# Attention scores on two row halves of the array, masks off TensorE, and PV in four column groups

**Profile.** One profiled execution on the slowest core, in us unless ns is written; L12 is line 12 of the kernel. 1 busy time (PEld: TensorE's weight loads), 2 busy tenths in 40 slices (PEclk: granted clock), 3 DMA queues, 4 the chain that ended last, 5 costly groups with the idle time before them and its releaser, 6 DMA issues. The chain is left out here.

```text
span 3058.6 us, 59817 instructions
## 1 busy us (share of the span) xinstructions
PE 2683.0 (88%) x17048; PEld 1981.6 (65%) x17048; DVE 1908.3 (62%) x3913; ACT 1524.8 (50%) x3397; POOL 466.0 (15%) x417
## 2 busy tenths in 40 slices
PE   6699999999999999957785677699999999999980
PEld 5555555555555555536663536588899999999970
DVE  5576666666666666636765373543357777777763
ACT  3256665666666666634443120232356777767750
POOL 0100000000000000006766254370000000000007
PEclk9789999999999999978896798599999999999995
DMA  4511111111111111010000201430126655666635
GB/s 157 157 22 23 22 22 22 22 25 27 23 22 22 22 22 22 11 54 14 14 7 6 27 0 38 163 112 14 58 90 200 204 197 190 194 199 205 195 123 153
DMA packets 147123, 237.08 MB, mean 78 GB/s; under 512 B 14184, under 2 KB 82808, under 8 KB 143760
## 3 DMA queue, kind: packets, MB, share of 16 engines
q1 hardware_dynamic: 125856, 204.27, 23.4%
q0 software_dynamic: 6144, 16.79, 1.7%
q10 hardware_dynamic: 14960, 14.42, 1.4%
HBM read 174.56 MB, written 49.81 MB: 73 GB/s over the span
## 5 line engine op out<-in xcount | busy, mean ns | idle before, releaser
L587 DVE TENSOR_REDUCE maxes<-ps_m 128x1 f32<-128x512 f32 (+3 forms) x1280 | 732.7, 601 | 384.3 <-PE ps_m L694 197.5
L651 ACT ACTIVATE probs<-ps_s 128x512 f32<-128x512 f32 (+1 forms) x1280 | 644.9, 549 | 447.3 <-PE ps_s L711 217.2
L711 PE MATMUL ps_s<-q_stack,k_stack 128*128 128x512 f32 (+1 forms) x1280 | 550.4, 434 | 4.8 <-ACT probs L651 4.6
L691 PE MATMUL ps_m<-k_stack,q_stack 96*128 96x512 f32 (+3 forms) x1280 | 513.9, 406 | 25.5 <-DMA k_stack<-q_k_hi 25.1
L711 PEld LDWEIGHTS ps_s<-q_stack,k_stack 128*128 128x128 f32 x1280 | 245.8, 192 | 295.8 <-ACT probs L651 254.6
L727 PE MATMUL ps_o<-probs,v_stack 128*32 128x512 f32 (+1 forms) x2560 | 339.2, 562 | 0.5 <-ACT probs L651 0.5
L1984 ACT ACTIVATE moe_silu<-ex_ps_g 128x256 f32<-128x256 f32 (+3 forms) x376 | 158.0, 420 | 317.9 <-PE ex_ps_u L142 188.1
L691 PEld LDWEIGHTS ps_m<-k_stack,q_stack 96*128 96x128 f32 x1280 | 253.6, 198 | 49.8 <-issue 25.3
L140 PE MATMUL ex_ps_y<-moe_dnh,moe_hh 128*128 128x256 f32 (+1 forms) x880 | 271.2, 308 | 0.0
L1934 DVE TENSOR_TENSOR moe_h<-moe_silu,ex_ps_u 128x256 f32<-128x256 f32 (+1 forms) x329 | 153.3, 466 | 157.0 <-ACT moe_silu L1984 153.6
L141 PE MATMUL ex_ps_y<-moe_dnl,moe_hh 128*128 128x256 f32 (+1 forms) x880 | 248.3, 282 | 0.0
(11 more groups left out here) (240 smaller groups left out, 5360.7 us busy)
## 6 DMA issues: line engine op xcount, KB each, us to landing
moe_up<-in_w_up SPq DMA_DIRECT2D x80, 768.0 KB, 6.8
moe_up<-in_w_up SPq DMA_DIRECT2D x40, 512.0 KB, 7.0
moe_dn<-in_w_down SPq DMA_DIRECT2D x40, 512.0 KB, 3.8
moe_dn<-in_w_down SPq DMA_DIRECT2D x40, 384.0 KB, 3.2
slots_in<-moe_zero SPq DMA_DIRECT2D x39, 256.0 KB, 2.1
moe_rows<-slots_in SPq DMA_DIRECT2D x39, 256.0 KB, 6.1
slots_out<-moe_y ACTq DMA_DIRECT2D x39, 256.0 KB, 6.9
q_k_hi<-qkh SPq DMA_DIRECT2D x8, 1024.0 KB, 4.2
```

The source lines that it names most:

```text
L587: dve.reduce_max(maxes[:, i, c:c + 1], ps_m[:, (u + x) % 3, 0:w], AX.X).then_inc(max_used, PER_MAX)
L651: act.activation(probs[:, t % (2 * TPC), q0:], ps_s[:, (u + t) % 3, q0:], ACT.Exp, scale=SCALE)\
L691: mm = pe.matmul(ps_m[:, (u + x) % 3, 0:w], q_st[u][0:MROW, i * P:(i + 1) * P], k_st[u][0:MROW, c * CT:c * CT + w], start=True, stop=not d ...
L711: mm = pe.matmul(out[:, q0:], k_st[u][:, kt * P:(kt + 1) * P], q_st[u][:, c * CT + q0:(c + 1) * CT], start=True, stop=diag < 0)
```

**Starting point.**

- median of 3 executions: 3061.22 us (3058.17 to 3062.31)
- the profiled execution: 3060.48 us, span 3058.6 us
- granted TensorE clock, mean of the span: 0.929
- busy: TensorE, VectorE, ScalarE, GpSimd: 2683.0, 1908.3, 1524.8, 466.0 us
- the attention's first score to its last exp: about 144 to 1340 us
- 120 to 700 us: TensorE, VectorE, ScalarE busy: 554.25, 382.01, 329.09 us

**Task.**

```
qkv = (x @ qkv_w + qkv_b).reshape(b, s, 3, h, hd)
q, k, v = (qkv[:, :, 0], qkv[:, :, 1], qkv[:, :, 2])
logits = jnp.einsum('bqhd,bkhd->bhqk', q, k)
causal_mask = jnp.triu(jnp.ones((s, s), bool), 1)
logits = jnp.where(causal_mask, -jnp.inf, logits) * scale
att = jax.nn.softmax(logits, axis=-1)
out = jnp.einsum('bhqk,bkhd->bqhd', att, v).reshape(b, s, d)
```

**Change tried.** The scores' stacks lose their padding: two heads share a pair of stack tiles, one on partitions 0 to 49, the other on 64 to 113, so that the two kinds of scores, which are of neighbouring heads, contract over different 64-row halves of the array. The mask matmuls are gone. For the maximum, VectorE adds the mask in the instruction that takes it (the diagonal tiles only); for the probabilities, GpSimd sets the entries of future keys to zero after the exponential, once for the four diagonal tiles of a chunk. PV covers two key tiles at a time, with the 512 queries cut in two halves of 256, so that two tiles x two halves fill the four column groups; the sums then need half as many matmuls, each with 36 columns instead of 18. Reading the turned maxima and the copies of PV's result move to later places within their engines' order, and the loops over heads are unrolled.

```diff
+TILES_OF = [(c, kt, max(kt - c * TPC, 0) * P) for c in range(4) for kt in range((c + 1) * TPC)]
...
+        def home(n):
+            return n // 2 % 2, HALF * (n % 2)
...
+                def drop_future_keys(n, c):
+                    at = CHUNK_END[c] * TPC % (2 * TPC) * CT
+                    pool.wait_ge(p_ready, n * NT + (CHUNK_END[c] + 1) * TPC + START)
+                    diagonal = probs[:, at:at + TPC * (CT + P)].rearrange("p (j w) -> p j w", w=CT + P)[:, :, 0:P]
+                    pool.affine_select(diagonal, diagonal, pattern=[[0, TPC], [1, P]], base=0, channel_multiplier=-1,
+                                       compare_op=ALU.is_ge, fill=0.0).then_inc(p_masked, 1)
...
+                def maximum(n, x):
                     i, c, w = MAXES[x]
                     dve.wait_ge(max_ps, n * NT + x + 1 + START)
-                    dve.reduce_max(maxes[:, i, c:c + 1], ps_m[:, (u + x) % 3, 0:w], AX.X).then_inc(max_used, PER_MAX)
+                    if (i + 1) * P == c * CT + w:
+                        if n * (SEQ // P) + i >= 2:
+                            dve.wait_ge(max_used, n * NT + MAXES_WITH_DIAGONAL[i - 2] + (1 if i >= 2 else 1 - NT) + START)
+                        dve.tensor_tensor_reduce(max_out[:, i % 2, 0:w], ps_m[:, (n + x) % 3, 0:w],
+                                                 g.const[:, C_MASK + CT - w:C_MASK + CT], 1.0, -3e38, ALU.add, ALU.max,
+                                                 maxes[:, i, c:c + 1]).then_inc(max_used, 1)
+                    else:
+                        dve.reduce_max(maxes[:, i, c:c + 1], ps_m[:, (n + x) % 3, 0:w], AX.X).then_inc(max_used, 1)
...
-                    mm = pe.matmul(ps_m[:, (u + x) % 3, 0:w], q_st[u][0:MROW, i * P:(i + 1) * P],
-                                   k_st[u][0:MROW, c * CT:c * CT + w], start=True, stop=not diagonal)
-                    if diagonal:
-                        mm = pe.matmul(ps_m[:, (u + x) % 3, w - P:w], g.ident_bf[:, :], g.mask_bf[:, 0:P],
-                                       start=False, stop=True)
-                    mm.then_inc(max_ps, 1)
+                    pe.matmul(ps_m[:, (n + x) % 3, 0:w], q_st[u][at:at + STACK, i * P:(i + 1) * P],
+                              k_st[u][at:at + STACK, c * CT:c * CT + w], start=True, stop=True).then_inc(max_ps, 1)
...
+                    pe.matmul(ps_s[:, (n + t) % 3, q0:], k_st[u][at:at + SCORED, kt * P:(kt + 1) * P],
+                              q_st[u][at:at + SCORED, c * CT + q0:(c + 1) * CT], start=True, stop=True).then_inc(s_ps, 1)
...
+                def times_v(n, q, half):
+                    c, first, _ = TILES_OF[q * TPC]
+                    if q in CHUNK_END:
+                        pe.wait_ge(p_masked, n * 4 + c + 1 + START)
+                    else:
+                        pe.wait_ge(p_ready, n * NT + q * TPC + 2 * half + 2 + START)
+                    if first == 0 and half == 0:
+                        pe.wait_ge(o_copied, n * 4 + c + START)
+                    for t in range(q * TPC + 2 * half, q * TPC + 2 * half + 2):
                         c, kt, q0 = TILES_OF[t]
-                        r = 32 * (kt % TPC)
-                        mm = pe.matmul(ps_o[r:r + 32, q0:], v_st[u][:, kt, :], probs[:, t % (2 * TPC), q0:],
-                                       start=kt < TPC, stop=kt >= c * TPC, tile_position=(0, r))
+                        at = t % (2 * TPC) * CT
+                        for side in range(2):
+                            lo, hi = max(q0, side * WIDE), (side + 1) * WIDE
+                            if lo < hi:
+                                r = 32 * (2 * side + kt % 2)
+                                mm = pe.matmul(ps_o[r:r + 32, lo - side * WIDE:], v_st[n % 3][:, kt, :],
+                                               probs[:, at + lo:at + hi], start=kt < 2,
+                                               stop=kt >= c * TPC + 2 * side, tile_position=(0, r))
                     mm.then_inc(pv_done, 1)
...
                     for q in range(GROUPS):
                         for r in range(TPC):
...
+                            if before:
+                                scores(n - 1, q * TPC + r)
+                            if now:
+                                scores_for_max(n, q * TPC + r)
+                            if r % 2 and q and before:
+                                times_v(n - 1, q - 1, r // 2)
+                            if r % 2 and q == 0 and old:
+                                times_v(n - 2, GROUPS - 1, r // 2)
```

More of the change, by code:

```diff
@@ L28 @@
 C_IDENT = 0
-C_MASK_QK = 128
-C_MASK_KQ = 256
-C_SEL = 512
+C_MASK = 128
+C_SEL = 640
 SELW = 18
[L33 to L42, removed]
+C_NEG_TAU = 712
+C_TAU_MASK = 716
+C_STEP = 748
+C_SAME_S = 780
+C_SAME_G = 796
+C_UPPER = 804
+C_LEFT = 932
+C_LIMITS = 940
+C_TILE = 956
+C_END = 996
 def host_constants():
@@ L49, in host_constants @@
     c[:, C_IDENT:C_IDENT + P] = np.eye(P)
[L50 to L54, removed]
+    c[:, C_MASK + CT - P:C_MASK + CT] = np.where(i[None, :] > i[:, None], MASKED, 0)
+    for side in range(2):
+        for j in range(HD + 1):
+            c[(i // HALF == side) & (i % 32 == j), C_SEL + side * SELW + j] = 1
+            c[(i // HALF == side) & (i % HALF == j if side == 0 else i % 32 == j), C_SEL + (2 + side) * SELW + j] = 1
     tau, s = i // NSTATE, i % NSTATE
@@ L411, in _ @@
                 in_pairs(pe, step)
-TILES_OF = [(c, kt, 0 if kt < c * TPC + 2 else CT // 2) for c in range(4) for kt in range((c + 1) * TPC)]
+TILES_OF = [(c, kt, max(kt - c * TPC, 0) * P) for c in range(4) for kt in range((c + 1) * TPC)]
 MAXES = [(i, c, min(CT, (i + 1) * P - c * CT)) for i in range(SEQ // P) for c in range(i // TPC + 1)]
+MAXES_WITH_DIAGONAL = [MAXES.index((i, i // TPC, (i % TPC + 1) * P)) for i in range(SEQ // P)]
 NT = len(TILES_OF)
@@ L426 @@
 TURN_AT = {3: 0, 4: 1, 7: 2, GROUPS: 3}
-O_AT = {CHUNK_END[c] + 1: c for c in range(4)}
+READ_TURNED_AT = {at + 1: c for at, c in TURN_AT.items()}
+O_AT = {CHUNK_END[c] + 2: c for c in range(4)}
 SUMS_AT = {5: 0, 6: 1, 8: 2, GROUPS + 1: 3}
 NORMALISE_AT = 2
-PER_MAX = 2
 HEADS = BATCH * H
+HALVES = 2 * GROUPS
 STACK = 3 * HD
-MROW = 96
+SCORED = STACK + 2
+HALF = P // 2
+WIDE = CT // 2
 SCALE = HD ** -0.5
@@ L452, in phase_attention @@
         sem = Semaphores(nc, ctx)
-        q_st = [sb(f"q_stack{u}", [P, SEQ], FR) for u in range(3)]
-        k_st = [sb(f"k_stack{u}", [P, SEQ], FR) for u in range(3)]
+        q_st = [sb(f"q_stack{u}", [P, SEQ], FR) for u in range(2)]
+        k_st = [sb(f"k_stack{u}", [P, SEQ], FR) for u in range(2)]
         v_st = [sb(f"v_stack{u}", [P, SEQ // P, 32]) for u in range(3)]
-        probs = sb("probs", [P, 2 * TPC, CT])
+        probs = sb("probs", [P, 2 * TPC * CT + CT])
+        max_out = sb("max_out", [P, 2, CT])
         maxes = sb("maxes", [P, SEQ // P, 4])
@@ L474, in phase_attention @@
         ones_r = sem("att_ones_r")
-        stack_in = [sem(f"stack_in{u}") for u in range(3)]
+        stack_in = [sem(f"stack_in{u}") for u in range(4)]
         v_in = sem("att_v_in")
         mrow_in = [sem(f"mrow_in{c}") for c in range(4)]
-        zeroed = sem("att_zeroed")
-        zero_rows = sem("att_zero_rows")
         max_ps = sem("max_ps")
@@ L488, in phase_attention @@
         p_ready = sem("p_ready")
+        p_masked = sem("p_masked")
         pv_done = sem("pv_done")
@@ L492, in phase_attention, with load_stacks @@
         fin_used = sem("fin_used")
[L494 to L500, removed]
+        def home(n):
+            return n // 2 % 2, HALF * (n % 2)
+        def load_stacks(sp, n):
+            if n >= 4:
+                sp.wait_ge(s_ps, (n - 3) * NT + START)
             b, h = batch_head(n)
@@ L503, in load_stacks, with load_mrow @@
             t = ds(b * SEQ, SEQ)
[L504 to L509, removed]
+            u, at = home(n)
+            first, second, third = (slice(at + j * HD, at + (j + 1) * HD) for j in range(3))
+            for dst, src in ((q_st[u][first, :], g.q_k_hi[rows_q, t]), (q_st[u][second, :], g.q_k_hi[rows_q, t]),
+                             (q_st[u][third, :], g.q_k_lo[rows_q, t]), (k_st[u][first, :], g.q_k_hi[rows_k, t]),
+                             (k_st[u][second, :], g.q_k_lo[rows_k, t]), (k_st[u][third, :], g.q_k_hi[rows_k, t])):
+                sp.dma_start(dst.bitcast(F32), src).then_inc(stack_in[n % 4], 16)
+        def load_mrow(sp, n, c):
+            u, at = home(n)
             sp.wait_ge(m_lo, n * 4 + c + 1 + START)
-            for r, part in ((MROW, mh), (MROW + 1, ml)):
+            for r, part in ((at + STACK, mh), (at + STACK + 1, ml)):
                 sp.dma_start(q_st[u][r:r + 1, c * CT:(c + 1) * CT].bitcast(F32).rearrange("o (t p) -> o t p", p=P),
@@ L521, in _ @@
             def _(sp):
+                load_stacks(sp, 0)
+                load_stacks(sp, 1)
                 sp.wait_ge(ones_r, 1 + START)
-                for u in range(3):
-                    sp.wait_ge(zeroed, 2 * u + 2 + START)
```

(167 more changed lines are left out.)

49 lines of the change are left out of this document (18 added, 31 removed).

**Outcome.** Change in run time: +15.2%.

The changed kernel takes 3526.1 us (median of 4, 3523.23 to 3529.6) against 3061.76 us before: ratio 1.152, 95% interval 1.15 to 1.154. It is 464 us slower.

What follows compares the result with a forecast made beforehand. TensorE was taken to bound the attention at full clock: 36.6 us a head, about 30 with overlap, 36.7 without, taken as 31.5. 32 heads save 163 us and the zeroed stacks about 10, giving 2888 us, range 2770 to 3030.

Steps and rivals of the forecast that it cites:

- The step that failed is the first: Middle of the attention: TensorE sets the pace, busy 597.63 of 600 us at full clock, 36.6 us a head.
- The scores' overlap: Scores on two row halves could overlap, so 18 us a head may become 11; a little better than even odds.
- The masks and sums off TensorE: TensorE loses, per head, 32 mask matmuls, 4.8 us, and half of the sums, 2.1 us.
- twice the pieces: PV comes in 20 pieces a head instead of 10, adding 3 us a head on TensorE.
- GpSimd's wait: PV waits four times a head for GpSimd's masking behind the exps, 1 us each, adding 4 us.
- An extra piece of PV: Each extra switch to PV on TensorE, with gaps at both ends of a piece, costs 0.3 us.
- Dropping the zeroed stacks: Leaving out the zeroed stacks saves about 10 us of the kernel, besides the savings in the heads.
- The way to the other side: Attention: halves don't overlap, switches and GpSimd's wait cost half again as much; 40 us a head, near 3165 us; slower 0.11.
- 31.5 us a head: Attention time per head, weighing partial overlap and waits hidden behind VectorE, between about 30 with overlap and 36.7 without.

**Why the prediction was wrong.**

2888 us was forecast, with 0.85 on faster; 3526.1 us was measured. The main cause: TensorE ran at its lower clock level, 1.2 GHz, in nearly all of the attention (granted clock 0.53 between 700 and 1300 us, against 1.00 before), and it was still the engine that set the pace. A head (one of the 32 pairs of batch and head) took 51.1 us instead of 36.6, and 14.5 x 32 heads = 464 us is the whole difference. With ScalarE's copy of PV's result (the product of the probabilities with v) moved ahead by two exponentials, and 80 extra matmuls once to raise the clock, the same attention kept 1.00, took 29.2 us a head, and the kernel took 2837.33 us.

The step that failed is the first, that TensorE sets the pace "at full clock", read from its 597.63 busy us of 600 before the change. The sum took every term from rows at the upper level and had no term for the level itself, as if it stayed whatever the instructions. The runs show two parts of the change at work. The waits alone didn't lower the clock; the row halves alone delayed its rise and, once it was up, let it hold; together they kept it down:

- **The row halves.** With the scores put back on 96 and 128 rows, the added rows holding zeros, and all else as changed, the clock was 1.00 from the second head on and the kernel took 3112.61 us. With the same scores, in the same order and equally dense at the lower level (0.43 us from one 512-column score to the next in both), on 48 and 50 rows of one half, it was 0.50 throughout and the kernel took 3932.28 us. TensorE's busy time told nothing of this: it was busy 380.00 of 380 us at 0.50 and 389.20 of 410 at 1.00, both in the run with the earlier copy alone (3030.8 us).
- **The wait for the copy.** Only two pairs of scores, instead of four, now lie between the last PV of a chunk of queries and the first of the next, and ScalarE copies the old chunk's result two exponentials later, so TensorE waits four times a head, 1.1 us at the lower level and 1.31 at the upper. On the row halves the upper level never lasted long with these waits: of its six falls four lay in one and two up to 2 us behind one, though three more of them were outlasted. On whole rows such waits, 0.92 us each there, left it at 1.00; whether waits of 1.31 us would have was not run. With the copy back in its old place, the clock rose once, at 684 us, and held to the end of the attention; with the 80 matmuls as well it rose in them and held, in all four executions. With the 80 matmuls but the late copy it fell 3.4 us after them, rose and fell twelve times more, and the kernel took 3528.82 us.

Of the 21.9 us a head between 51.1 and 29.2, the copy's place is 3.2 directly (51.1 - 47.9, which a head took at the lower level with the copy moved; the 51.1 hold the six short rises) and the level 18.7 (47.9 - 29.2).

The Trainium skill ("TensorE: Matmul & The Clock Gate", Part 1, "What's actually happening") says that the lower level is the default and that activity releases the throttle. The direction agrees: the 80 matmuls on the whole array raised the clock within their 12 us. The profile's busy share doesn't show it, though: it was 100% for 380 us at the lower level.

The other terms, point by point:

- *The scores' overlap*, given "a little better than even odds", was there: paired scores start within 0.01 us, and a pair of 512-column scores takes 0.34 us at the upper level, against 0.48 for two in a row before. The Trainium skill ("TensorE: Matmul & The Clock Gate", "Part 3: Packing small matmuls — row/col tiling") has small matmuls at different tile positions run concurrently in the same array; the trace agrees. The saving was put at 7 us a head (18 to 11); 0.14 us a pair makes at most 5.6 for 40 pairs, by an estimate from these rows.
- *The masks and sums off TensorE* (6.9 us a head) against *twice the pieces and GpSimd's wait* (7 us) was forecast to come out even without overlap, 36.7 us a head. With the scores on whole rows, where they can't overlap, a head took 37.8 us, of which 3.7 was the wait for the copy; without it some 34.1, by an estimate, as that was not run. By that estimate the two costs were priced too high together.
- *An extra piece of PV* was put at 0.3 us. At the upper level a piece holds the array for 0.57 us (509.93 to 510.50 us), two for 1.14, and the whole piece before held it for 0.98 (703.31 to 704.29 us): 0.16 us more.
- *GpSimd's wait* was put at 4 us a head. Its masking takes 0.636 us, and with the earlier copy and the 80 matmuls TensorE's weight loads waited for it 29.8 us in 850, or about 1 us a head. The price was too high.
- *The wait for the copy* was not in the sum at all, though both places in the engines' orders stood in the diff.
- *Dropping the zeroed stacks* (10 us) brought nothing: the first score starts at 144.42 us against 143.75, now released by the load of the rows of ones, which are issued last.
- *The way to the other side* was named as no overlap and dear switches, 40 us a head. The kernel came out on the other side with the overlap there and cheap masking.
- *31.5 us a head* lies between the 29.2 that a head took at the upper level without the wait for the copy and an estimated 34 with it (29.2 and four waits of 1.31 us).

Open: what decides the moment at which the clock rises in an unchanged pattern (six times in the changed kernel, once, at 684 us, with the earlier copy); why, after the same 80 matmuls and the same 0.48 us wait behind them, it fell with the late copy and held with the early one, though TensorE had met no wait for the copy by then; and why, with the row halves but PV in 10 pieces as before, it went up and down (3117.24 us), where the wait for the copy was about 0.5 us.

**What to carry to other kernels.**

When a change lets matmuls use fewer rows of the array, or adds a wait of a microsecond to TensorE's loop, treat the granted clock as a term of the sum: read it by stretch before and after, and compare one and the same piece of the loop at both levels. A loop may hold either level; where it does, removing TensorE's waits and raising the clock once, with extra matmuls on the whole array, can decide whether the change pays (3526 us without, 2837 with, 3061 before the change). A busy share of 100% doesn't say which level the engine runs at.

**What the hardware showed that was not expected.**

- TensorE was busy without a gap for 380 us (300 to 680 us, copy moved) and the granted clock stayed at 0.50; at 684 us it went to 1.00 in the middle of the pattern.
- After one burst of 80 matmuls the same instructions with the same 0.48 us wait kept the clock at 1.00 in one run and lost it 3.4 us after the burst in another.
- Rows of zeros raised it: the same scores on 96 and 128 rows instead of 48 and 50 took a head from 64.2 to 37.8 us.
- Adding the mask within the maximum cost VectorE nothing in the instruction itself, 0.679 us against 0.688 for the plain maximum of the same width, and 0.08 us to read its result.
